# Norm scalars of 14 sequences worked out in attention's last steps, and feed-forward's first two steps interleaved with them

## The edit

The scalars are split in 14 sequences and 2 (`PARTS`) in place of 15 and 1. Those of the 14 are worked out in attention's steps `NT-3` to `NT-1`, with squares, logarithm and exponential on ScalarE and one refining step on VectorE in place of the Newton steps. The steps of the drain are interleaved with feed-forward's steps 0 to 2 on all engines. The scalars of the last two sequences are worked out in feed-forward's steps 3 to 6. PSUM banks of the moves and of `w1` and `w2` products change, and steps up to 9 (`FFN_HEAD`) of feed-forward are written out before its loop, so that loading, splitting and preparing the next layer's weights move from steps 1 to 3 to steps 3 to 9.

```diff
@@ -36,6 +36,7 @@
...
+FFN_HEAD = 10
...
-    for j in range(1, TILES + lag):
-        body(Tile(layer, SEQS - 1, j))
-
-
...
+        body(Tile(layer, SEQS - 1, n - (SEQS - 1) * TILES))
...
+def seq_steps(eng, begun, lag, body, beside):
...
+    for s in range(begun, FFN_HEAD):
         body(s, s)
-    with eng.Fori(lag + 1, SEQS) as s:
+    with eng.Fori(FFN_HEAD, SEQS) as s:
         body(s, None)
...
-        PARTS = ((0, SEQS - 1), (SEQS - 1, SEQS))
-        MOVE_BANK = (0, 6)
-        W1_BANK = (2, 4, 7)
+        PARTS = ((0, SEQS - 2), (SEQS - 2, SEQS))
+        MOVE_AT = ((2, 3 * P), (7, 0))
+        W1_BANKS = ((3, 4), (5, 6), (0, 2))
+        FOLD = NT - 3
...
-                tile_steps(pool, l, BEGUN[l], 3, step)
...
                     if n == 0:
                         pool.wait_ge(norm_ready, 2 * l + 1)
-                    if n == 1:
-                        pool.wait_ge(w1_hi, l + 1)
-                        nc.gpsimd.tensor_tensor(w1_hl[:, 1, :].bitcast(F32R), w1_s[:, :], w1_hl[:, 0, :],
-                                                ALU.subtract).then_inc(w1_lo, 1)
-                    if n == 3:
+                    if n == FFN_HEAD - 1:
                         pool.wait_ge(norm_ready, 2 * l + 2)
                         if l + 1 < DEPTH:
                             split_wqkv(l + 2)
...
-                seq_steps(pool, 6 if l + 1 == DEPTH else 3, ffn, lambda k: step(Tile(l + 1, 0, k)) if l + 1 < DEPTH else None)
+                ffn(0, 0)
+                pool.wait_ge(w1_hi, l + 1)
+                nc.gpsimd.tensor_tensor(w1_hl[:, 1, :].bitcast(F32R), w1_s[:, :], w1_hl[:, 0, :], ALU.subtract).then_inc(w1_lo, 1)
+                step(Tile(l, SEQS - 1, TILES + 1))
+                seq_steps(pool, 1, 6 if l + 1 == DEPTH else 3, ffn, lambda k: step(Tile(l + 1, 0, k)) if l + 1 < DEPTH else None)
...
                 if t.back(1).there():
                     squares(t.back(1))
                 evict(t)
+                norms(t)
...
+            def norms(t):
+
+
+                if t.at(FOLD):
+                    act.wait_ge(f_diff, t.layer + 1)
+                    nc.scalar.activation(h_mom[:, 3, 0:n0, :].rearrange("p n a -> p (n a)"), h_diff[:, 0:2 * n0], ACT.Square,
+                                         scale=(DIM / 8.0) ** 0.5).then_inc(f_sq, 1)
+                if t.at(FOLD + 1):
+                    act.wait_ge(f_read, t.layer + 1)
+                    nc.scalar.activation(f_var[:, :, 1], f_d, ACT.Square, scale=(DIM / 16.0) ** 0.5).then_inc(f_sq2, 1)
+                if t.at(FOLD + 2):
+                    act.wait_ge(f_veps, t.layer + 1)
+                    nc.scalar.activation(f_ln, f_root[:, :, 3], ACT.Ln).then_inc(f_lnd, 1)
+                    act.wait_ge(f_lnd, t.layer + 1)
+                    nc.scalar.activation(f_root[:, :, 1:3], f_ln.unsqueeze(2).to_broadcast([P, n0, 2]), ACT.Exp,
+                                         scale=-0.5).then_inc(f_seed, 1)
...
-                tile_steps(act, l, BEGUN[l], 4, step)
-
-
-                act.wait_ge(ffn_w_in, 16 * N_FFN_W * (l + 1))
-                nc.scalar.activation(w1_hl[:, 0, :].bitcast(F32R), w1_s[:, :], ACT.Copy).then_inc(w1_hi, 1)
-                act.wait_ge(x_attn, NT * (l + 1))
-                if l + 1 < DEPTH:
-                    load_attn(l + 1)
-                act.wait_ge(norm_ready, 2 * l + 1)
+                tile_steps(act, l, BEGUN[l], NT + 1, step)
...
-                    if n == SEQS:
+                    if n == 3 and l + 1 < DEPTH:
+                        act.wait_ge(x_attn, NT * (l + 1))
+                        load_attn(l + 1)
+                    if n == FFN_HEAD - 1:
                         act.wait_ge(norm_ready, 2 * l + 2)
...
-                    if n == 2 and l + 1 < DEPTH:
+                    if n == FFN_HEAD - 3 and l + 1 < DEPTH:
                         split_wqkv(l + 2)
...
-                seq_steps(act, 5 if l + 1 == DEPTH else 2, whole, beside)
+                evict(Tile(l, SEQS - 1, TILES + 1))
+                act.wait_ge(ffn_w_in, 16 * N_FFN_W * (l + 1))
+                nc.scalar.activation(w1_hl[:, 0, :].bitcast(F32R), w1_s[:, :], ACT.Copy).then_inc(w1_hi, 1)
+                exponents(Tile(l, SEQS - 1, TILES + 1))
+                evict(Tile(l, SEQS - 1, TILES + 2))
+                nc.scalar.preload_act_table_set("gelu_and_others")
+                act.wait_ge(norm_ready, 2 * l + 1)
+                ffn(1, 1)
+                exponents(Tile(l, SEQS - 1, TILES + 2))
+                exponents(Tile(l, SEQS - 1, TILES + 3))
+                seq_steps(act, 2, 5 if l + 1 == DEPTH else 2, whole, beside)
...
+            def fold_rows(l):
+
+                dve.wait_ge(h_st, NT * l + n0)
+                nc.vector.memset(f_root[:, :, 4:5], -0.5)
+                nc.vector.memset(f_stepv[:, :, 1:2], 1.5)
+                nc.vector.memset(f_tri[:, :, 2:3], -0.25).then_inc(f_const, 1)
+                st = halves_of(0, n0)
+                nc.vector.tensor_reduce(out=h_diff[:, 0:2 * n0], in_=st[:, :, 1, :], axis=AXX, op=ALU.subtract).then_inc(f_diff, 1)
+                nc.vector.tensor_reduce(out=several(slice(0, 3, 2), 0, n0), in_=st[:, :, 1:3, :], axis=AXX, op=ALU.add).then_inc(f_sum, 1)
+
+            def spread_of_halves(l):
+
+                dve.wait_ge(f_sum, l + 1)
+                dve.wait_ge(f_sq, l + 1)
+                nc.vector.tensor_reduce(out=flat(1, 0, n0), in_=several(slice(2, 4), 0, n0), axis=AXX, op=ALU.add).then_inc(mom_ready, 1)
...
+            def join(l):
+
+
+                moved = moved_at(0, 0, n0)
+                dve.wait_ge(mom_ready, 2 * l + 1)
+                dve.wait_ge(mom_moved, 2 * l + 1)
+                dve.wait_ge(f_const, l + 1)
+                nc.vector.tensor_tensor(f_tri[:, :, 1], h_mom[:, 0, 0:n0, 0], moved[:, 0, :], ALU.add)
+                nc.vector.tensor_tensor(f_var[:, :, 0], h_mom[:, 1, 0:n0, 0], moved[:, 1, :], ALU.add)
+                nc.vector.tensor_tensor(f_d, h_mom[:, 0, 0:n0, 0], moved[:, 0, :], ALU.subtract).then_inc(f_read, 1)
+
+            def variance_of_rows(l):
+
+                dve.wait_ge(f_sq2, l + 1)
+                nc.vector.tensor_reduce(out=f_d, in_=f_var, axis=AXX, op=ALU.add).then_inc(f_v, 1)
+                dve.wait_ge(f_v, l + 1)
+                nc.vector.tensor_scalar(f_root[:, :, 3], f_d, 1.0 / DIM, EPS, ALU.mult, ALU.add).then_inc(f_veps, 1)
+
+            def scalars_of_rows(l):
+
+                dve.wait_ge(f_seed, l + 1)
+                nc.vector.tensor_reduce(out=f_stepv[:, :, 0], in_=f_root[:, :, 1:5], axis=AXX, op=ALU.mult).then_inc(f_y, 1)
+                dve.wait_ge(f_y, 4 * l + 1)
+                nc.vector.tensor_reduce(out=f_root[:, :, 0], in_=f_stepv, axis=AXX, op=ALU.add).then_inc(f_y, 1)
+                dve.wait_ge(f_y, 4 * l + 2)
+                nc.vector.tensor_reduce(out=f_tri[:, :, 0], in_=f_root[:, :, 0:2], axis=AXX, op=ALU.mult).then_inc(f_y, 1)
+                nc.vector.tensor_reduce(out=norm[:, 0, 0:n0, 0], in_=f_root[:, :, 0:2], axis=AXX, op=ALU.mult).then_inc(f_y, 1)
+                dve.wait_ge(f_y, 4 * l + 4)
+                nc.vector.tensor_reduce(out=norm[:, 1, 0:n0, 0], in_=f_tri, axis=AXX, op=ALU.mult).then_inc(norm_own, 1)
...
+            def last_moments(l):
...
+                dve.wait_ge(h_st, NT * (l + 1))
+                st = halves_of(a, b)
+                nc.vector.tensor_reduce(out=df, in_=st[:, :, 1, :], axis=AXX, op=ALU.subtract).then_inc(h_step, 1)
+                nc.vector.tensor_reduce(out=several(slice(0, 3, 2), a, b), in_=st[:, :, 1:3, :], axis=AXX, op=ALU.add).then_inc(h_step, 1)
...
+            def last_join(l):
...
+                moved = moved_at(1, a, b)
+                dve.wait_ge(mom_ready, 2 * l + 2)
+                dve.wait_ge(mom_moved, 2 * l + 2)
+                nc.vector.tensor_tensor(total, h_mom[:, 0, a:b, 0], moved[:, 0, :], ALU.add)
+                nc.vector.tensor_tensor(var, h_mom[:, 1, a:b, 0], moved[:, 1, :], ALU.add)
+                nc.vector.tensor_tensor(diff, h_mom[:, 0, a:b, 0], moved[:, 0, :], ALU.subtract).then_inc(mom_read, 1)
...
+            def last_roots(l):
...
+                dve.wait_ge(mom_read, l + 1)
...
                 if front:
+                    if t.at(FOLD):
+                        fold_rows(t.layer)
...
                 maxima(0)
+                if t.at(FOLD):
+                    spread_of_halves(t.layer)
+                if t.at(FOLD + 1):
+                    variance_of_rows(t.layer)
+                if t.at(FOLD + 2):
+                    scalars_of_rows(t.layer)
...
-                if t.at(NT + 2):
-                    roots(t.layer, 0)
-                if t.at(NT + 3):
-                    neighbours(t.layer, 0)
                 if o.there():
                     dve.wait_ge(wo_done, o.done())
+                    if t.at(FOLD):
+                        join(t.layer)
+                    if t.at(FOLD + 2):
+                        neighbours(t.layer, 0)
```

(187 more changed lines are left out.)

38 lines of the change are left out of this document (20 added, 18 removed).

## The program it belongs to

```python
def _layer(x, wqkv, qs, ksc, wo, lg, lb, w1, b1, w2, b2):
    ...
    x = x + o @ wo                      # attention's end
    h = shift_token(x)                  # columns 64..127 come from the row before
    mu = h.mean(-1, keepdims=True)
    var = h.var(-1, keepdims=True)
    h = (h - mu) / jnp.sqrt(var + 1e-05) * lg + lb
    h = h @ w1 + b1
    a, g = jnp.split(h, 2, axis=-1)
    h = a * jax.nn.gelu(g, approximate=False)
    return x + h @ w2 + b2
```

## Baseline

| what | before |
|---|---|
| time, median of 3 runs | 1450.18 us (1449.01 to 1450.3) |
| profiled execution: its own time / its span | 1454.39 / 1452.6 us |
| mean granted TensorE clock | 0.975 |
| TensorE matmul busy | 1362.1 us, 94% |
| ScalarE busy | 1217.3 us, 84% |
| VectorE busy | 1094.5 us, 75% |
| GpSimd busy | 1044.2 us, 72% |
| chain that ended last | TensorE 62%, ScalarE 22% |

### Profiler output for the unedited kernel

One profiled execution on the slowest core, in us unless ns is written; L12 is line 12 of the kernel. 1 busy time (PEld: TensorE's weight loads), 2 busy tenths in 40 slices (PEclk: granted clock), 3 DMA queues, 4 the chain that ended last, 5 costly groups with the idle time before them and its releaser, 6 DMA issues.

```text
span 1452.6 us, 44643 instructions
## 1 busy us (share of the span) xinstructions
PE 1362.1 (94%) x14991; PEld 1108.7 (76%) x15023; DVE 1094.5 (75%) x3163; ACT 1217.3 (84%) x3935; POOL 1044.2 (72%) x981
## 2 busy tenths in 40 slices
PE   7987899999999999979998999999999999988996
PEld 6975677777777777767886777777777777777885
DVE  5867788888888888865446888888888888865664
ACT  5767899999999999965665999999999999975785
POOL 5878878887887887853223888888788788853675
PEclk9999999999999999988999999999999999987998
DMA  5101111111111111110000211111111111100011
GB/s 160 42 12 38 34 33 44 37 36 38 38 36 33 43 33 40 34 43 5 0 0 19 60 36 33 38 38 40 33 43 33 37 33 43 34 19 1 22 36 58
DMA packets 48072, 51.91 MB, mean 36 GB/s; under 512 B 6189, under 2 KB 32785, under 8 KB 48017
## 3 DMA queue, kind: packets, MB, share of 16 engines
q1 hardware_dynamic: 45280, 48.65, 12.9%
q10 hardware_dynamic: 2736, 2.58, 0.6%
HBM read 9.26 MB, written 4.19 MB: 9 GB/s over the span
## 4 chain that ended last, share of the span: by engine, by line
PE 62%; ACT 22%; issue 6%; DVE 5%; POOL 3%; DMA 1%; ACTq 0%; SPq 0%; POOLq 0%; DVEq 0%
ACT prob L659 13%; PE ps L1499 9%; PE ps L1359 9%; PE ps L1396 9%; PE ps L1371 7%; PE ps L1530 5%; PE ps L1420 5%; PE ps L1469 4%; PE ps L1436 4%; ACT sq L677 3%; ACT kT L699 3%; ACT va L705 2%; PE ps L1388 2%; PE ps L1456 2%; DMA x<-in_x_dram 1%
## 5 line engine op out<-in xcount | busy, mean ns | idle before, releaser
L659 ACT ACTIVATE prob<-ps,smax 128x128 f32<-128x128 f32 x1024 | 364.9, 390 | 2.2 <-DVE smax L1084 2.2
L1090 DVE TENSOR_TENSOR sT<-ps,tab 128x512 f32<-128x512 f32 x512 | 325.9, 678 | 43.2 <-ACT sq L677 39.7
L478 POOL TENSOR_TENSOR prob<-prob,rsum 128x512 f32<-128x512 f32 x256 | 266.3, 1041 | 111.6 <-DVE rsum L1076 111.5
L463 POOL TENSOR_TENSOR qk_sum<-sT 128x1024 f32<-128x1024 f32 x128 | 302.3, 2362 | 51.7 <-DVE sT L1090 50.3
L1359 PE MATMUL ps<-wqkv_hl,hT 128*128 128x512 f32 x1152 | 330.7, 413 | 1.9 <-DVE u L1195 1.1
L471 POOL TENSOR_TENSOR qk_sum<-qk_sum,rn 128x512 f32<-128x512 f32 x256 | 261.7, 1043 | 63.9 <-DVE rn L1136 58.7
L659 ACT ACTIVATION_READ_ACCUMULATOR prob<-ps,smax 128x1 f32 x1024 | 237.1, 232 | 0.0
L1359 PEld LDWEIGHTS ps<-wqkv_hl,hT 128*128 128x128 f32 x1152 | 198.4, 190 | 30.2 <-issue 1.9
L1084 DVE TENSOR_REDUCE smax<-ps 128x4 f32<-128x512 f32 x256 | 174.8, 683 | 55.1 <-PE ps L1396 53.1
L668 ACT ACTIVATE pT<-ps 128x512 f32<-128x512 f32 x256 | 160.2, 626 | 47.9 <-PE ps L1371 47.9
L1371 PE MATMUL ps<-id_f,prob 128*128 128x128 f32 x1024 | 165.6, 285 | 2.9 <-ACT qT L697 1.9
(11 more groups left out here) (175 smaller groups left out, 2503.4 us busy)
## 6 DMA issues: line engine op xcount, KB each, us to landing
vb<-va SPq DMA_DIRECT2D x224, 128.0 KB, 2.2
xpair<-xf SPq DMA_DIRECT2D x64, 128.0 KB, 2.0
x<-in_x_dram SPq DMA_DIRECT2D x16, 256.0 KB, 2.7
out_dram<-x SPq DMA_DIRECT2D x16, 256.0 KB, 2.3
wqkv_s<-in_wqkv_dram SPq DMA_DIRECT2D x1, 768.0 KB, 4.7
wqkv_s<-in_wqkv_dram ACTq DMA_DIRECT2D x1, 768.0 KB, 4.1
w_s<-in_w_dram ACTq DMA_DIRECT2D x2, 341.0 KB
rot_s<-in_rot_dram SPq DMA_DIRECT2D x1, 512.0 KB, 6.2
```

What stands on the lines that cost most here:

```text
L463: nc.gpsimd.tensor_tensor(qk_sum[:, :, :], qk_c[:, :, :], qk_s[:, :, :], ALU.add).then_inc(summed, 1)
L478: nc.gpsimd.tensor_tensor(part, part, rsum[:, a * PAIRS:(a + 1) * PAIRS].unsqueeze(2).to_broadcast([P, PAIRS, P]), ALU.mult).then_inc(pn_r ...
L659: last = nc.scalar.activation(prob[:, j, :], ps[:, 3 + a, i * P:(i + 1) * P], ACT.Exp, bias=smax[:, j:j + 1], accum_out=psum_p[:, j:j + 1])
L1090: return nc.vector.tensor_tensor(dst[:, w, :].rearrange("p a (h d) -> p a h d", d=DH)[:, :, :, to:to + n], ps[:, w, :].rearrange("p a (h d ...
```

## Measured

New time over old: 1.0103, so slower.

The changed kernel takes 1467.14 us (median of 4, 1462.52 to 1468.81) and the kernel before 1450.24 us: a ratio of 1.0103, with a 95% interval of 1.0068 to 1.0139. The change makes the kernel slower by about 1%, 15 to 17 us.

A forecast was written before the change was run, and what follows sets the result against it. It took the attention to feed-forward handover, a chain through all engines, as setting the pace, not TensorE's peak. Gains of 29.5 us less 11 of costs, some 18 us, gave 1432 us, range 1422 to 1443.

The forecast's parts named there:

- 27.5 us from the new order before the scalars' waits: Handover to feed-forward in both layers: gains of 16.5 and 13 us, less 2 us for layer 0's table and weight preparation.
- 9 us for these waits: Both layers: 2.5 us per layer for 14 sequences' scalars in attention's steps, 2 per layer for feed-forward's steps 4 and 6.
- the work behind attention's end shrinks to 17.5 us: After attention ends: 1.4 us of first product, about 1.5 of handover and 14.6 for two sequences replace 34.0 and 30.5.
- two things in the drain cancel: Drain: ScalarE's eviction, split and table load (3.5 us) before attention's last probabilities cost about what removing the scalars gives back.
- The idle time that the forecast meant to fill: Gaps in the 21.2 us drain, to be filled with the first sequence's normalisation, transposes and most of its `w1` product.
- The waits of feed-forward's steps 4 and 6: Feed-forward's steps 4 and 6: waits for the moved scalars cost 2 us per layer.
- The scalars of 14 sequences in attention's last steps: Attention's steps where ScalarE is already busy 7.62 of 8 us: a charge of 2.5 us per layer.
- preparing the next layer's rotation table and weights: Full feed-forward steps of layer 0: the next layer's rotation table and weight split cost 2 us.
- the forecast against a low clock: Drain and the stretch behind it: clocks of 0.79 and 0.78 before; a clock falling anyway belonged to the contrary outcome.
- the contrary case that the forecast named: Drain as long, clock low, attention's last three steps 3 us longer each: about 1454 us; chance 0.05 of over 0.2% slower.

## Looking back

### Why the prediction was wrong

It forecast 1432 us, a gain of 18; the kernel became slower by 15 to 17 us.

- **The main cause.** The norm scalars cost about twice as much in their new places as in the old, mostly through one place in VectorE's order. With all of them left out, the changed kernel took 1441.3 us and the kernel before 1439.0 us: ratios of 0.9932 and 0.9912 to the full kernel before. So the scalars cost 0.88%, or 12.8 us, where they stood, and 1.0103 - 0.9932 = 1.71%, or 24.8 us, where they are now. The difference, 12 us, is most of the 15; the rest is within the intervals of these runs, whose 95% bounds leave each cost uncertain by some 4 to 6 us. In the changed kernel VectorE reads the moved values of the last two sequences behind the split of the transposed sequence. With these reads alone put ahead of the split the kernel took 1455.9 us (1.0035), 9.9 us less for the same work. In the forecast's terms: it expected 27.5 us from the new order before the scalars' waits (29.5 less 2 for the next layer's table and weights), and 9 us for these waits. The runs show 10 us without any scalars, which the old order without them gains as well, and 24.8 us for the scalars.
- **The step that failed first** was that the work behind attention's end shrinks to 17.5 us, with attention's end where it was, and that this gives 29.5 us. The trace of the changed kernel shows 24.3 and 25.5 us behind that end, and an end that comes later. The forecast let two things in the drain cancel: that the scalars leave it, and that ScalarE's work for the first sequence comes in. They do not. ScalarE's table load, eviction and split of that sequence stand ahead of attention's last probabilities, and the first product stands ahead of the last product with the values. In layer 0 attention's last output product starts 20.0 us behind the one just ahead of the drain in the kernel before, 15.4 us without scalars, and 22.3 us without scalars but interleaved: the scalars' removal gives 4.6 us and interleaving takes 6.9. What feed-forward wins, attention loses: the two orders take the same time within the runs' intervals. The idle time that the forecast meant to fill was latency of a chain in which every engine is a link, and an engine that works on something else when the chain reaches it lengthens the chain.
- **The waits of feed-forward's steps 4 and 6** were named, and priced at 2 us per layer. With the scalars of the last two sequences alone left out, the changed kernel took 1451.7 us (0.9999), so they cost 15.1 us in all, 7.5 per layer. The forecast did not ask what the reads stand behind. Each takes 0.15 us or little more, but it stands behind a split that ends only after the step's last product, and the `w2` product needs the bank that it reads. TensorE idles 1.65 to 1.72 us there, four times in all; putting the reads ahead of the split took away 9.9 of the 15.1 us.
- **The scalars of 14 sequences in attention's last steps** were priced at 2.5 us per layer from ScalarE's load. With them alone left out the kernel took 1457.2 us (1.0042): 8.8 us, 4.4 per layer. In the trace of layer 0 step 61 takes 1.5 us more than before, step 62 no more and step 63 2.9 us more. By that trace, what costs most is not ScalarE's load but small steps that wait for one another: five reductions and a move between the scores and the output product, 2.6 us in step 63.
- **Right** was that preparing the next layer's rotation table and weights costs about 2 us in full feed-forward steps: in the trace the step with the table takes 9.1 us in place of 7.3. Also right, and of no use, was the forecast against a low clock: in layer 0 it rises from 0.79 to 0.85 in the drain and from 0.78 to 0.93 behind it. Of the contrary case that the forecast named, priced at 1454 us, a drain as long as before came true (23.0 us for 21.2), and the stretched last steps about half (4.3 us of 9 in layer 0); the measured time lies 13 us beyond it, about what the waits in feed-forward's steps 4 and 6 cost over their price (15.1 us for 4).

### What to carry to other kernels

Before a gap is filled, ask whether it is spare time or the latency of a chain through all engines. Work put into an in-order program ahead of a link of that chain makes the chain longer, and a kernel with the work left out, in the old order and in the new, tells the two apart. Price a small operation by what stands ahead of it in its engine's program and by who waits for its result (here a bank), not by its own length: three reads of 0.15 us behind the wrong instruction were part of a cost of 9.9 us.

### What was not expected of the hardware

A short idle time sometimes cost more than itself. After 1.72 us without a matmul in feed-forward's step 4 of layer 0, in a stretch with matmuls on either side, the 24 matmuls of a `w2` product took 4.57 us in place of 2.84: the granted clock fell from its upper level (2.4 GHz) to its lower (1.2 GHz) for a while, with a mean of 0.79 from 672 to 680 us. In layer 1 the same product took 4.20 us. Behind 1.66 and 1.65 us of idle time in step 6 it took 2.94 us, at a granted clock of 1.00. With the idle times gone it took 2.84 us in all four places. The 1.76 us in attention's step 63 show both outcomes too: in layer 0 the six projections behind them took 1.64 us, in layer 1 2.87 us. So these runs show that an idle time of this length can be followed by the lower clock, and not what decides it.

Small VectorE operations took five times their usual length while GpSimd worked. In the Newton steps of layer 1 of the changed kernel, in VectorE's timeline, two of the 128x8 operations take 0.97 and 0.90 us; GpSimd's timeline shows two operations of 1.04 and 1.05 us that run beside them and end just before they do:

```profile
1347.19 0.97 DVE L191 SCALAR_TENSOR_TENSOR e_tmp<-e_tmp 128x8 f32<-128x8 f32 x1
1348.20 0.17 DVE L183 TENSOR_TENSOR e_tmp<-e_tmp 128x8 f32<-128x8 f32 x1
1348.40 0.90 DVE L187 TENSOR_TENSOR e_tmp<-e_tmp 128x8 f32<-128x8 f32 x1
```

```profile
1347.10 1.04 POOL L623 TENSOR_TENSOR xn<-xf,norm 128x512 f32<-128x512 f32 x1
1348.22 1.05 POOL L625 TENSOR_TENSOR xn<-xn,norm 128x512 f32<-128x512 f32 x1
```

The Trainium skill, "GPSIMD Engine Reference", section "1. Specifications", says that GpSimd shares its SBUF interfaces with VectorE, with contention for VectorE instructions in a 2-port perf mode or with two SBUF inputs. These lines agree: both slow operations read two SBUF tensors. An operation that reads one can be slow too: with the reads put ahead of the split, in step 4 of layer 0, a `tensor_scalar` of the Newton steps took 0.90 us beside such an operation of GpSimd, and no run shows whether it was in such a mode.

```profile
680.71 0.90 DVE L178 TENSOR_SCALAR e_tmp<-e_tmp 128x8 int32<-128x8 int32 x1
```
